# The moments of h taken from PSUM by VectorE, with a new order of VectorE's and GpSimd's work

**Profile.** How to read it: one execution, slowest core, us unless ns; L and a number is a source line. 1 busy time by engine, 2 the same in 40 slices (tenths; PEclk the granted TensorE clock), 3 DMA queues, 4 the chain that set the end, 5 groups by cost and what they waited for, 6 DMA issues and landing times.

```text
span 825.1 us, 17516 instructions
## 1 busy us (share of the span) xinstructions
PE 630.9 (76%) x4777; PEld 576.2 (70%) x4777; DVE 558.9 (68%) x2148; ACT 420.7 (51%) x1014; POOL 520.4 (63%) x572
## 2 busy tenths in 40 slices
PE   2668788888778887888877734399999999999300
PEld 1557587777767777777766533299999999999300
DVE  3355778777787677776766356277777777777365
ACT  1225566667566676567655521155555555555200
POOL 2111035787778877788776777267878777777500
PEclk9979899999999999999999955599999999999755
DMA  4600001111110111110000112323333333332399
GB/s 108 178 19 2 18 20 30 32 41 48 44 38 27 46 47 39 57 37 29 25 22 20 33 32 72 83 76 90 95 94 92 90 90 90 90 95 81 106 366 319
DMA packets 76151, 60.22 MB, mean 73 GB/s; under 512 B 11554, under 2 KB 69684, under 8 KB 76116
## 3 DMA queue, kind: packets, MB, share of 16 engines
q1 hardware_dynamic: 52980, 33.51, 14.9%
q0 software_dynamic: 12416, 21.20, 7.6%
q10 hardware_dynamic: 10720, 5.11, 2.1%
HBM read 32.43 MB, written 27.28 MB: 72 GB/s over the span
## 4 chain that ended last, share of the span: by engine, by line
POOL 37%; issue 19%; DVE 18%; PE 15%; DMA 6%; ACT 3%; SPq 1%; DVEq 1%; POOLq 1%; ACTq 0%
POOL yrows L473 14%; POOL xrows L402 13%; DVE stats L730 4%; DMA fc1T<-yrows 3%; PE psA L1259 3%; PE psB L1259 3%; DVE src L747 3%; PE psC L1270 3%; POOL rstd L390 3%; POOL hkeep L430 2%; POOL rstd_h L390 2%; POOL turns L471 2%; DVE mv L735 2%; DVE stats_h L730 2%; DVE hkeep L875 1%
## 5 line engine op out<-in xcount | busy, mean ns | idle before, releaser
L402 POOL DMA_INDIRECT xrows<-n3x,slot_i x160 | 189.0, 1181 | 49.0 <-issue 47.2
L473 POOL DMA_INDIRECT yrows<-n3x,hidT x164 | 162.6, 991 | 37.8 <-issue 25.8
L660 ACT ACTIVATE n3x<-attn,hidT 128x128 f32<-128x128 f32 x164 | 57.0, 394 | 90.9 <-DVE attn L973 90.9
L990 DVE COPY fc_now<-fc1T 128x512 f32 x164 | 65.4, 440 | 51.5 <-issue 51.4
L390 POOL TENSOR_TENSOR rstd<-mv,neg_half 128x5 f32<-128x5 f32 x48 | 63.4, 1322 | 45.6 <-DVE mv L735 45.2
L1054 PE MATMUL psC<-x1T,w 128*128 128x320 f32 x256 | 88.5, 451 | 0.6 <-ACT x1T L543 0.3
L1259 PE MATMUL psA<-km,fc_now 128*128 128x128 f32 x656 | 88.0, 278 | 0.0
L1259 PE MATMUL psB<-km,fc_now 128*128 128x128 f32 x656 | 87.5, 277 | 0.0
L1270 PE MATMUL psC<-tail,srcT 128*128 128x128 f32 x656 | 86.7, 275 | 0.0
L504 ACT ACTIVATE hidT<-psC,cols 128x320 f32<-128x320 f32 x128 | 64.9, 550 | 40.6 <-PE psC L1054 40.5
L1061 PE MATMUL psC<-w,hidT 128*128 128x128 f32 x640 | 81.9, 275 | 0.0
(11 more groups left out here) (216 smaller groups left out, 1373.6 us busy)
## 6 DMA issues: line engine op xcount, KB each, us to landing
hidT<-xrows SPq DMA_DIRECT2D x164, 65.0 KB
xin<-in_x SPq DMA_DIRECT2D x16, 375.0 KB
hidT<-yrows SPq DMA_DIRECT2D x8, 640.0 KB, 7.8
fc1T<-yrows SPq DMA_DIRECT2D x8, 640.0 KB, 8.6
yrows<-n3x,hidT POOLq DMA_INDIRECT x164
xrows<-n3x,slot_i POOLq DMA_INDIRECT x160, 2.7
out<-src ACTq DMA_DIRECT2D x8, 256.0 KB, 6.9
out<-srcT ACTq DMA_DIRECT2D x8, 256.0 KB, 7.6
```

The costliest lines, as they stand in the source:

```text
L402: pool.indirect_dma_start(xrows[:, :], bass.IndirectOffsetOnAxis(slot_i[0:n, par, k, t:t + 1], 0), n3x[0:n, par, k, t, :], None, compute_o ...
L473: pool.indirect_dma_start(yrows[:, :], bass.IndirectOffsetOnAxis(xj[:, r, v, D + 1:].bitcast(i32), 0), yj[:, r, v, :], None, compute_op=AL ...
L660: last = nc.scalar.activation(yj[:, r, v, :], y_b[:, 1 - q, v, :], ACT.Copy, scale=xj[:, r, v, D:D + 1])
L990: last = nc.vector.tensor_copy(fc1_now[:, q, v, :], fc1T[:, bass.ds(e * (2 * HID), 2 * HID)])
```

**Starting point.**

| | before |
|---|---|
| time, median of 3 | 827.48 us (827.28 to 829.14) |
| profiled execution | 827.28 us, span 825.1 us |
| PE busy | 630.9 us (76%) |
| VectorE (DVE) busy | 558.9 us (68%) |
| ScalarE (ACT) busy | 420.7 us (51%) |
| GpSimd (POOL) busy | 520.4 us (63%) |
| mean granted TensorE clock | 0.916 |
| chain that ended last, by engine | POOL 37%, issue 19%, DVE 18%, PE 15%, DMA 6%, ACT 3% |

**Task.**

```python
h = _L0_tok_ref(x, W, b)                      # (16, 623, 128): an exponential moving average over time
h = h + attn_block(_layernorm(h))             # linear attention, _ln, relu FFN, _ln with g2 and be2
h = h + _L0_ffn_ref(_layernorm(h))            # top 2 of 8 experts, silu gate
# attn_block ends in _ln(x + ff, g2, be2) = (..) * rsqrt(v + eps) * g2 + be2
```

**Change tried.** ScalarE's two copies of h from PSUM (psA) into hkeep and GpSimd's sum hkeep + be2 are gone. VectorE reads the moments of h from psA, and writes h + be2 from psA into hkeep in two instructions, both right after it has written attn and before it picks the top experts. VectorE's shift of the first residual moves ahead of the sum h + n2 and the moments of that sum. On GpSimd the inverse deviation of h comes directly after that of the second residual, that of the first residual moves up by up to one transfer, and one of the ten transfers now follows the inverse deviation of h2.

```diff
--- before.py
+++ after.py
@@ -162,7 +162,7 @@
         psX = (psB[:, 2, :], psC[:, 2, :])
 
         NAMES = """first_loaded eps_ready lift_mean lift_step lift_ready fold_done fold_step folded weights_loaded consts_ready setup_pool setup_pe setup_act setup_dve x_loaded_even x_loaded_odd x_transposed xs_ready u_ready h_ready
-            h_transposed h_kept stats_h_done h_moments h_rstd src_ready src_transposed srcT_ready
+            h_transposed stats_h_done h_moments h_rstd src_ready src_transposed srcT_ready
             kv_done k_exp k_act v_ready km_ready q_done q_exp q_act qm_ready kvacc_done kv_masked num_done den_ready z_ready attn_ready
             attn_transposed attnT_ready proj_done stats_1_done r1_moments r1_bias r1_rstd n1_ready n1_transposed
             x1T_ready ffn1_done hid_ready ffn2_done r2_ready stats_2_done r2_moments r2_bias r2_rstd
@@ -404,7 +404,7 @@
 
             def step(i, par):
 
-                cuts = (3, 3, 7) if isinstance(i, int) and i == B + 2 else (7, 8, 9)
+                cuts = 4 if isinstance(i, int) and i == B + 2 else 8
                 if isinstance(i, int) and i == 1:
                     pool.wait_ge(s["weights_loaded"], WEIGHTS)
                 b = i - 5
@@ -419,48 +419,40 @@
                     nc.gpsimd.tensor_tensor(dest[:], dest[:], dest_step[:], ALU.add).then_inc(s["dest_ready"], 1)
                     pool.wait_ge(s["consts_ready"], CONSTS)
                     need(pool, s["dest_set"], b + 1)
-                    send(b, 1 - par, 0, cuts[0])
-                b = i - 1
-                if live(b):
-
-                    pool.wait_ge(s["consts_ready"], CONSTS)
-                    need(pool, s["h_kept"], b + 1)
-                    need(pool, s["src_ready"], b + 1)
-                    hb = t3(hkeep[:, bass.ds(b * TP, TP)])
-                    nc.gpsimd.tensor_tensor(hb, hb, bc(be2_bc), ALU.add).then_inc(s["hb_ready"], 1)
+                    send(b, 1 - par, 0, cuts - 1)
+                b = i - 3
+                if live(b):
+
+                    inv_std(b, mv_2, rstd_2, "r2", s["n2_ready"])
+                b = i
+                if live(b):
+
+                    inv_std(b, mv_h, rstd_h, "h", s["src_ready"])
                 b = i - 5
                 if live(b):
 
-                    send(b, 1 - par, cuts[0], cuts[1])
-                b = i - 3
-                if live(b):
-
-                    inv_std(b, mv_2, rstd_2, "r2", s["n2_ready"])
-                b = i - 5
-                if live(b):
-
-                    send(b, 1 - par, cuts[1], cuts[2])
-                b = i
-                if live(b):
-
-                    inv_std(b, mv_h, rstd_h, "h", s["src_ready"])
+                    send(b, 1 - par, cuts - 1, cuts)
                 b = i - 3
                 if live(b):
 
                     need(pool, s["n2_ready"], b + 1)
                     nc.gpsimd.tensor_tensor(t3(n2[:]), t3(n2[:]), bc(g2_bc), ALU.mult).then_inc(s["n2g_ready"], 1)
+                b = i - 1
+                if live(b):
+
+                    inv_std(b, mv_1, rstd_1, "r1", s["n1_ready"])
                 b = i - 5
                 if live(b):
 
-                    send(b, 1 - par, cuts[2], 10)
-                b = i - 1
-                if live(b):
-
-                    inv_std(b, mv_1, rstd_1, "r1", s["n1_ready"])
+                    send(b, 1 - par, cuts, 9)
                 b = i - 3
                 if live(b):
 
                     inv_std(b, mv_3, rstd_3, "h2", s["n3_ready"])
+                b = i - 5
+                if live(b):
+
+                    send(b, 1 - par, 9, 10)
 
             pipeline(pool, step)
 
@@ -575,13 +567,6 @@
                 if live(b):
 
                     hidden(b, 3)
-                b = i
-                if live(b):
-
-                    act.wait_ge(s["setup_dve"], SETUP)
-                    need(act, s["h_transposed"], b + 1)
-                    nc.scalar.activation(hkeep[:, bass.ds(b * TP, 512)], psA[:, 0, :], ACT.Copy)
-                    nc.scalar.activation(hkeep[:, bass.ds(b * TP + 512, 128)], psA[:, 1, 0:128], ACT.Copy).then_inc(s["h_kept"], 1)
                 b = i - 2
                 if live(b):
 
@@ -822,6 +807,18 @@
                         last = nc.vector.tensor_tensor(attn[:, t0 * 128:(t0 + n) * 128].rearrange("p (t h e) -> p t h e", h=H, e=DH), ps,
                                                        z[:, 1, t0:t0 + n, :].unsqueeze(3).broadcast_to([128, n, H, DH]), ALU.mult)
                     last.then_inc(s["attn_ready"], 1)
+                b = i
+                if live(b):
+
+                    dve.wait_ge(s["consts_ready"], CONSTS)
+                    need(dve, s["h_transposed"], b + 1)
+                    moments(b, pair(psA, 0, 1), stats_h, mv_h, s["stats_h_done"], s["h_moments"])
+                    if isinstance(i, int) and i == 0:
+                        dve.wait_ge(s["weights_loaded"], WEIGHTS)
+                    for t0, n, ps in ((0, 4, psA[:, 0, :]), (4, 1, psA[:, 1, 0:128])):
+                        last = nc.vector.tensor_tensor(hkeep[:, bass.ds(b * TP + t0 * 128, n * 128)].rearrange("p (t n) -> p t n", n=D),
+                                                       ps.rearrange("p (t n) -> p t n", n=D), be2_bc[:].unsqueeze(1).broadcast_to([128, n, D]), ALU.add)
+                    last.then_inc(s["hb_ready"], 1)
                 b = i - 4
                 if live(b):
 
@@ -853,12 +850,6 @@
                 b = i
                 if live(b):
 
-                    dve.wait_ge(s["consts_ready"], CONSTS)
-                    need(dve, s["h_kept"], b + 1)
-                    moments(b, kept(b), stats_h, mv_h, s["stats_h_done"], s["h_moments"])
-                b = i
-                if live(b):
-
                     need(dve, s["src_transposed"], b - 1)
                     normalise(b, [tile(src[:, par, :], t) for t in range(NT)], pair(psA, 0, 1), mv_h, rstd_h, s["h_rstd"], s["src_ready"])
                 b = i - 1
@@ -866,6 +857,10 @@
 
                     need(dve, s["proj_done"], b + 1)
                     moments(b, pair(psB, 0, 1, 256), stats_1, mv_1, s["stats_1_done"], s["r1_moments"])
+                b = i - 1
+                if live(b):
+
+                    shift(b, mv_1, rstd_1, shift_1, "r1", s["n1_ready"])
                 b = i - 3
                 if live(b):
 
@@ -879,10 +874,6 @@
                     dve.wait_ge(s["consts_ready"], CONSTS)
                     need(dve, s["h2_ready"], b + 1)
                     moments(b, kept(b), stats_3, mv_3, s["stats_3_done"], s["h2_moments"])
-                b = i - 1
-                if live(b):
-
-                    shift(b, mv_1, rstd_1, shift_1, "r1", s["n1_ready"])
                 b = i - 4
                 if live(b):
 
@@ -1208,7 +1199,7 @@
                 if live(b):
 
                     need(pe, s["src_ready"], b + 1)
-                    need(pe, s["h_kept"], b + 1)
+                    need(pe, s["hb_ready"], b + 1)
                     transposes(pair(psA, 0, 1), [tile(src[:, par, :], t) for t in range(NT)], s["src_transposed"])
                 b = i - 2
                 if live(b):
```

**After the run.** The kernel now needs 5.5% more time.

The changed kernel takes 873.09 us (median of 4 runs, 869.24 to 878.7) against 827.38 us (827.04 to 829.14): a ratio of 1.0553, 95% interval 1.0494 to 1.0613, so 45.7 us slower. The profiled execution took 873.11 us with a span of 871.3 us.

The account below looks back on a forecast made before the run. A GpSimd and VectorE loop was taken to bound the 26.2 us turn; 1.25 - 1.3 + 0.94, about 0.9 us a turn, gave 10 us over eleven turns, plus 1 us at the end: 816.5 us, range 808 to 824.

Parts of the forecast that it names:

- the sum: Net gain per pipeline turn: 1.25 - 1.3 + 0.94, about 0.9 us.
- the seven transfers at the head of the turn: GpSimd's first part of the GpSimd and VectorE loop said to bind the 26.2 us turn.
- My worst case: Pipeline: kvm's 0.94 us stays, first residual's wait grows to 1.8; turn 0.5 us longer, about 833 us; slower by over 0.3%: 0.08.
- The loop of GpSimd and VectorE: Binds each turn; losing GpSimd's 1.56 us sum and VectorE's 2.15 us of waits brings src about 1.25 us earlier.
- the sum from PSUM: h + be2 moved to VectorE, set against the 2.15 us of waits; attn, of like size, took 0.89 us.
- The wait given back: VectorE's first-residual shift waits for its inverse deviation behind GpSimd's 1.5 us product with g2: about 1.3 us new wait.
- The earlier kvm: ScalarE normalises the first residual earlier, so VectorE's 0.94 us wait for kvm should vanish.

**Why the prediction was wrong.**

**The main cause was not in the sum.** I forecast 816.5 us and it became 873.09. The change moves the tenth of GpSimd's ten transfers of a turn behind the inverse deviation of h2. VectorE's normalise, which overwrites the n3x buffer that these ten transfers read, waits for all ten to land, and it can start as soon as that inverse deviation is there. So a whole transfer, 3.9 us from the start of its issue to landing, longer where the load of x moves at the same time, came to stand in the loop of every turn. The changed kernel's normalise waited 64.0 us for transfers in 14 turns, the kernel before 3.0 us in 2. Two runs fix it from both sides. The kernel before with that one transfer moved and nothing else took 868.3 us, 42 us more, and its normalise waited 69.0 us for transfers. The changed kernel with every instruction in its place, but with VectorE waiting only for the five transfers that read the half it overwrites, took 809.9 us: 63.2 us less, against 64.0 us of waiting.

**The step that failed.** I took a transfer on GpSimd for issue time and a place in GpSimd's order alone. I costed the seven transfers at the head of the turn as the loop and put the move of the last one at nothing, without asking who waits for it. My worst case was 833 us and had no such wait either. The wait was in the code (VectorE, ahead of its normalise into n3x), with 3.0 us in 2 cases in the trace. The last transfer began at 340.58 and the normalise at 346.25 us: 5.7 us apart, with this transfer needing about 4 us (3.6 to 4.3 in six turns of that kernel), so the slack was under 2 us and a move behind two inverse deviations had to use it up.

**The loop of GpSimd and VectorE: right.** I said that 1.56 us of GpSimd's sum leave it, that VectorE's idle 0.74 and 1.41 us before the shift and src go, and that the sum from PSUM costs about 0.89 us. In the changed kernel both waits are gone and the sum took 0.85 us (also two instructions for 640 columns). The mechanism shows undisturbed in the run with the finer semaphores, where a turn takes 25.2 us against 26.2. I had forecast 0.9 us a turn. That these two agree is partly luck. By the waits measured, the sum would be 1.25 us for src, less 1.8 for the wait given back, plus 0.8 for kvm, which gives 0.25. VectorE's wait for u (7.6 us in 10 turns before, off the list after) is a term of 0.76 us that I left out, and with it the estimate is 1.0.

**The wait given back: right in kind, short in size.** I put 1.3 us on the shift of the first residual, which now waits for an inverse deviation behind GpSimd's product with g2. It is 1.80 us in the changed kernel, and 19.9 us in 11 turns with the finer semaphores. This is the size that I had kept for the worst case. The product itself is late because it waits 2.41 us for ScalarE's n2, and ScalarE waits for VectorE's shift of the second residual, at 331.74 us, right ahead of src.

**The earlier kvm: right, but only without the new wait.** VectorE's wait for kvm was 9.2 us in 10 turns before. It is 9.3 in 8 turns in the changed kernel and 1.3 us in all with the finer semaphores. That TensorE's late start at the lower clock keeps it there is my reading, not shown by itself.

**The total without the new wait.** The kernel with the finer semaphores took 809.9 us, and my 816.5 us left out what the change gives before the full turns: the inverse deviation of h of the fifth sequence begins at 119.21 us there and at 128.37 us in the kernel before. That is 9.2 us earlier. The eleven turns after it add 11.3 us, so that of the sixteenth sequence begins 20.5 us earlier, and the span ends 19.3 us earlier.

**The clock.** Between 150 and 420 us TensorE waits 47.2 us in nine turns for the normalised n3x of the changed kernel, 6.7 us at the longest, and the granted clock falls to about 0.50 in each of these turns, for a mean of 0.90 from 120 to 420 us against 1.00. It follows from the wait: with the wait gone and the order kept, the clock is 1.00 again. I did not measure its share by itself. As an estimate, 25.2 us plus 4.4 us of waiting is 29.6 us of the 30.4 measured for a turn, which leaves about 0.8 us for the slow matmuls and the waits that they cause.

**What made a late transfer worse.** With the tenth transfer put back ahead of the inverse deviation of h2, the time was still 855.9 us and the last transfer of the turn looked at needed 6.8 us to be seen as landed, where it takes about 3.9 without a load of x. With the load of x also held until after the normalise, it was 822.0 us. The load starts as soon as TensorE has transposed x. In the kernel before this was at 345.3 us, 4.7 us after the last transfer had begun; in the kernel with the transfer put back it was at 337.15, just ahead of the last transfer at 337.41. TensorE transposes x 3.6 us after src in both. It is the transfer that came late: it began 0.1 us ahead of the transposes of src before, and 4.8 us behind them here, since the product with g2 now waits for ScalarE and the inverse deviation of the first residual stands ahead of the transfer as well. The data show that the load's time matters by 34 us there; whether it is shared DMA engines or something else that delays the transfer was not measured by itself. In the changed kernel the same later load gained only 8 us, and 59.1 of the 64.0 us of waiting stayed. The Trainium skill, "DMA: Bandwidth & Descriptors", Rules for kernel authors, says that queues of different issuing engines share the same 16 DMA engines and interleave; this trace agrees: in the changed kernel the DMA share is 1.01 with 293 GB/s at 372 to 374 us, while one small transfer of GpSimd, issued at 371.21, is waited for and the load of x and a store of 520 KB, both issued by SyncE, are under way.

**What to carry to other kernels.**

A transfer out of a buffer is also a lock on it: before moving one, look for whoever writes that buffer next, and count from the start of the issue to the landing, not the issue alone. Read this for the very transfer that is moved: it was 3.9 us here, where the median transfer took 2.5. Read the slack of each wait that shows nothing or little in the profile, as last issue to first use, since a change of order uses it up without any engine's work growing. Where a wait turns out long, ask first whether it waits for more than it must: half the transfers read the other half of the buffer here, and a second semaphore turned 5.5% slower into 2.0% faster.

**What the runs showed of the hardware.**

- An indirect transfer of 128 rows from SBUF, issued by GpSimd, took 2.4 to 2.7 us from the start of its issue to landing (the eighth and ninth of a turn, 150 to 300 us, changed kernel with the load of x held back). The tenth, of 111 rows, took 3.8 to 4.2 us there, and 3.6 to 4.3 us in the kernel before. The fifth, of 111 rows too, took 3.6 to 4.1 us in the kernel before. Why the shorter ones take longer is open.
- Beside a load of 375 KB the transfer of 111 rows took 6.8 us in one turn of the changed kernel with that transfer put back, and 3.9 us in a turn of the changed kernel where the load had been issued 3.0 us ahead of it. Beside that load and a store of 520 KB it took 5.96 us.
- The Trainium skill, "DMA: Bandwidth & Descriptors", Anatomy of one DMA, puts the fixed part of a transfer from GpSimd at about 2.0 us, mostly the receipt of the last write. This case's 2.4 to 2.7 us for 128 rows of 130 words agree in kind; the 3.9 us for 111 rows are not explained by it.
- With TensorE idle from about 372 to 379 us its granted clock read 1.00, 0.95 and 0.50 in successive windows of 2 us, and 0.50 was still there from 380 to 382 us, after matmuls had begun again.
